# The small operations of a normalisation, made once for four tiles instead of once for each

**Profiler page.** How to read it: one execution, slowest core, us unless ns; L and a number is a source line. 1 busy time by engine, 2 the same in 40 slices (tenths; PEclk the granted TensorE clock), 3 DMA queues, 4 the chain that set the end, 5 groups by cost and what they waited for, 6 DMA issues and landing times.

```text
span 481.6 us, 8594 instructions
## 1 busy us (share of the span) xinstructions
PE 441.7 (92%) x2346; PEld 245.3 (51%) x2346; DVE 458.3 (95%) x1094; ACT 357.4 (74%) x645; POOL 371.7 (77%) x273
## 2 busy tenths in 40 slices
PE   3877788999999999999999999999999999999996
PEld 2543334555555555555555555555555555555554
DVE  3999999999999999999999999999999999999976
ACT  2473667788778787877878788787887877878861
POOL 3594867777798787778887777888787779878883
PEclk9598999999999999999999999999999999999999
DMA  7700022121222221122222121222212121111112
GB/s 215 243 1 0 1 89 88 45 88 46 87 88 87 87 69 62 61 70 87 87 87 87 44 82 49 87 87 87 87 53 78 47 84 44 45 44 46 44 46 88
DMA packets 36290, 35.08 MB, mean 73 GB/s; under 512 B 2224, under 2 KB 36272, under 8 KB 36272
## 3 DMA queue, kind: packets, MB, share of 16 engines
q1 hardware_dynamic: 36272, 34.87, 21.8%
HBM read 18.09 MB, written 16.78 MB: 72 GB/s over the span
## 4 chain that ended last, share of the span: by engine, by line
DVE 65%; issue 24%; PE 6%; DVEq 3%; DMA 1%; SPq 0%; POOLq 0%; ACT 0%
DVE w_sum L1009 10%; DVE pooled L1014 8%; DVE z_lo L943 8%; DVE bn L956 8%; DVE zero_bank L1050 7%; DVE xs L1045 7%; DVE d_lo L950 3%; DVE zero_bank L963 2%; PE product L380 2%; PE product L381 2%; PE product L382 2%; DVEq L251 1%; DMA w_nat<-in_L_ffn_weight 1%; DVE z L1077 1%; DVE attn L1022 1%
## 5 line engine op out<-in xcount | busy, mean ns | idle before, releaser
L380 PE MATMUL product<-z_hi,w_hi 128*128 128x512 f16 x384 | 146.3, 381 | 7.6 <-DVE z_lo L943 3.1
L381 PE MATMUL product<-z_lo,w_hi 128*128 128x512 f16 x384 | 146.0, 380 | 0.0
L382 PE MATMUL product<-z_hi,w_lo 128*128 128x512 f16 x384 | 145.9, 380 | 0.0
L809 POOL TENSOR_TENSOR pooled_in<-keys_w,w_sum_inv 128x512 f32<-128x512 f32 x64 | 81.5, 1273 | 61.3 <-ACT w_sum_inv L626 56.9
L798 POOL TENSOR_TENSOR keys_w<-keys,w 128x512 f32<-128x512 f32 x64 | 81.3, 1270 | 16.2 <-ACT keys L614 16.2
L786 POOL TENSOR_TENSOR both<-attn,ffn 128x512 f32<-128x512 f32 x63 | 79.9, 1270 | 12.2 <-issue 5.0
L1009 DVE TENSOR_TENSOR_SCAN w_sum<-w,zero_bank 128x512 f32<-128x512 f32 x64 | 77.6, 1212 | 2.1 <-ACT w L608 0.5
L1014 DVE TENSOR_TENSOR_SCAN pooled<-pooled_in,zero_bank 128x512 f32<-128x512 f32 x64 | 75.9, 1186 | 2.0 <-POOL pooled_in L809 2.0
L653 ACT ACTIVATE ffn<-product,b_col,row_dn 128x512 f32<-128x512 f32 x63 | 49.0, 777 | 27.7 <-PE product L382 26.0
L608 ACT ACTIVATE w<-product,att_bias,att_scale 128x512 f32<-128x512 f32 x64 | 49.8, 778 | 26.4 <-PE product L382 24.9
L635 ACT ACTIVATE z<-xs,z_bias,rs 128x256 f32 (+1 forms) x120 | 64.8, 589 | 3.4 <-DVE z_bias L997 3.4
(11 more groups left out here) (95 smaller groups left out, 759.0 us busy)
## 6 DMA issues: line engine op xcount, KB each, us to landing
xs<-in_L_attn_hidden_states SPq DMA_DIRECT2D x32, 512.0 KB, 3.4
result<-xs SPq DMA_DIRECT2D x31, 512.0 KB, 2.8
result<-xs SPq DMA_DIRECT2D x2, 256.0 KB, 2.4
wka_nat<-in_L_attn_Wka SPq DMA_DIRECT2D x1, 256.0 KB, 2.7
w_nat<-in_L_attn_Wk SPq DMA_DIRECT2D x1, 256.0 KB, 3.1
w_nat<-in_L_ffn_weight SPq DMA_DIRECT2D x1, 256.0 KB, 6.2
w_nat<-in_L_attn_Wv SPq DMA_DIRECT2D x1, 256.0 KB, 6.4
gamma_row<-in_L_attn_gamma SPq DMA_DIRECT2D x1, 128.0 KB, 4.8
```

The costliest lines, as they stand in the source:

```text
L380: pe.matmul(bank[:], w_hi[m][:, f, rows], hi[:, f, :], start=(f == 0), stop=False)
L381: pe.matmul(bank[:], w_hi[m][:, f, rows], lo[:, f, :], start=False, stop=False)
L382: last = pe.matmul(bank[:], w_lo[m][:, f, rows], hi[:, f, :], start=False, stop=(f == H - 1))
L809: pool.tensor_tensor(pooled_in[:, i, h], keys_w[:, i, h], w_sum_inv[:, i, h], ALU.mult).then_inc(pin_done, 1)
```

**Timings so far.**

- time, median of three: 483.89 us (483.13 to 484.07)
- profiled execution: time, span: 483.38 us, 481.6 us
- busy: TensorE, VectorE, ScalarE, GpSimd: 92%, 95%, 74%, 77% of the span
- the chain that ended last: VectorE 65%, issue 24%, TensorE 6%
- `bn_stats` (L956): 128 operations, 410 ns each
- four `bn_aggr` of a tile (L963): 0.36 us together, in the timeline
- store of a tile, issue to landing: 2.8 us, median
- load of a tile, issue to landing: 3.4 us, median
- the sync queue's stores in mid-span: issued at 244.90, 258.92 and 272.97 us

**Reference program.**

```python
def _layernorm(x, eps=1e-05):
    m = mean(x, -1); v = var(x, -1)
    return (x - m) / sqrt(v + eps)

def attn(h):                        # h = layer_norm(xn) * gamma + beta
    keys = h @ Wk.T + bk
    values = h @ Wv.T + bv
    w = exp((keys @ Wka.T + bka) / sqrt(256))
    w = w / cumsum(w, axis=1)
    return cumsum(w * keys, axis=1) * values

def ffn(xn):                        # both operands quantised, blocks of 32
    scales = max(abs(blocks)) / 7.5
    xd = nearest_on_grid(blocks / scales) * scales
    return xd @ wd.T + bias

out = x + attn(xn) + ffn(xn)        # xn = _layernorm(x)
```

**Modification.** The buffers of the statistics and coefficients hold four tiles instead of two. From step 2 on, the nine small operations of VectorE and the two of ScalarE are made in every fourth step only (2, 6, ..., 26), over the coefficients of tiles n+2 to n+5 at once, so that an operation has 16 or 32 elements in a row instead of 4 or 8. In steps -2, -1 and 0 they are made for tile 0, for tile 1, and for tiles 2 and 3. The statistics are taken for tile n+5 in step n instead of n+2; to get ahead, steps 0, 1 and 2 each take those of two tiles. The ring still has eight slots and the loads are as before. The loop has five turns instead of six.

```diff
 Z_RING = 4
+GROUP = 4
+AHEAD = 5
...
-    TURNS = (B - 4 - LOOP0) // UNROLL
+    TURNS = (B - AHEAD - 2 - LOOP0) // UNROLL
...
-        mean_var = small(16, 2, J, 2)
-        half_rad = small(32, 2, 2, J)
-        rs_t = small(48, 2, 2, J)
-        z_root = small(64, 2, J)
-        amax = small(128, 2, J, D // BLK)
-        grid_unit = small(192, 2, J, D // BLK)
+        mean_var = small(16, GROUP, J, 2)
+        half_rad = small(64, 2, GROUP, J)
+        rs_t = small(96, 2, GROUP, J)
+        z_root = small(128, GROUP, J)
+        amax = small(192, 2, J, D // BLK)
+        grid_unit = small(256, 2, J, D // BLK)
...
-        bn = sb("bn", [P, 2, J, 6])
-        rad_ln = sb("rad_ln", [P, 2, 2, J])
-        rad = sb("rad", [P, 2, 2, J])
-        rs_guess = sb("rs_guess", [P, 2, 2, J])
-        rs = sb("rs", [P, 2, 2, J])
-        z_bias = sb("z_bias", [P, 2, J])
-        z_gain = sb("z_gain", [P, 2, J])
+        bn = sb("bn", [P, GROUP, J, 6])
+        rad_ln = sb("rad_ln", [P, 2, GROUP, J])
+        rad = sb("rad", [P, 2, GROUP, J])
+        rs_guess = sb("rs_guess", [P, 2, GROUP, J])
+        rs = sb("rs", [P, 2, GROUP, J])
+        z_bias = sb("z_bias", [P, GROUP, J])
+        z_gain = sb("z_gain", [P, GROUP, J])
...
+        def grouped(k):
+
+            if k in (FIRST, -1):
+                return k + 2, k + 3
+            if k == 0:
+                return 2, 4
+            return (0, GROUP) if k > 0 and k % GROUP == 2 else None
+
+        def groups_before(n, k):
+
+            return k + 2 if k <= 0 else (n - 2) // GROUP + 3
...
                         if j == 0:
-                            wait(act, z_coef, n + 2)
+                            wait(act, z_coef, n + 2 if k < 1 else (n + 1) // GROUP + 3)
                             wait(act, zt_done, 2 * (n - 1) + 2)
                             wait(act, q_done, n)
                         ins = act.activation(z[:, i, j], xs[:, (n + 1) % X_RING, j], ACT.Identity,
-                                             bias=z_bias[:, i, j:j + 1], scale=rs[:, i, 1, j:j + 1])
+                                             bias=z_bias[:, (k + 1) % GROUP, j:j + 1], scale=rs[:, 1, (k + 1) % GROUP, j:j + 1])
                         if j == J - 1:
                             ins.then_inc(z_done, 1)
 
 
                 def guess():
 
-                    if runs(n, 2):
-                        wait(act, rad_step, 2 * (n + 2) + 2)
-                        act.activation(rad_ln[:, k % 2], rad[:, k % 2], ACT.Ln).then_inc(lnr_done, 1)
-                        wait(act, lnr_done, n + 3)
-                        act.activation(rs_guess[:, k % 2], rad_ln[:, k % 2], ACT.Exp, scale=-0.5).then_inc(guess_done, 1)
+                    if grouped(k) and runs(n, 2):
+                        lo, hi = grouped(k)
+                        c = groups_before(n, k)
+                        wait(act, rad_step, 2 * c + 2)
+                        act.activation(rad_ln[:, :, lo:hi], rad[:, :, lo:hi], ACT.Ln).then_inc(lnr_done, 1)
+                        wait(act, lnr_done, c + 1)
+                        act.activation(rs_guess[:, :, lo:hi], rad_ln[:, :, lo:hi], ACT.Exp, scale=-0.5).then_inc(guess_done, 1)
...
-                def tile_stats(j):
-                    if runs(n, 2):
-                        if j == 0:
-                            wait(dve, x_in[(k + 2) % UNROLL], 16 * ((n + 2) // UNROLL) + 16)
-                        dve.bn_stats(bn[:, i2, j, :], xs[:, (n + 2) % X_RING, j]).then_inc(bn_done, 1)
-
-                def tile_mean_var():
-                    if runs(n, 2):
-                        if k <= 1:
-                            wait(dve, bn_done, bn_counted)
-                        for j in range(J):
-                            dve.bn_aggr(mean_var[:, i2, j, :], bn[:, i2, j, :]).then_inc(aggr_done, 1)
+                def tile_stats(t=None):
+
+                    if t is None and not runs(n, AHEAD):
+                        return
+                    q, r = (t, t) if t is not None else (n + AHEAD, (k + AHEAD) % GROUP)
+                    wait(dve, x_in[r % UNROLL], 16 * (q // UNROLL) + 16)
+                    for j in range(J):
+                        dve.bn_stats(bn[:, r % GROUP, j, :], xs[:, q % X_RING, j]).then_inc(bn_done, 1)
+
+                def tile_mean_var(t=None):
+                    if t is None and not runs(n, AHEAD):
+                        return
+                    q, r = (t, t) if t is not None else (n + AHEAD, (k + AHEAD) % GROUP)
+                    if t is not None:
+                        wait(dve, bn_done, J * (q + 1))
+                    for j in range(J):
+                        dve.bn_aggr(mean_var[:, r % GROUP, j, :], bn[:, r % GROUP, j, :]).then_inc(aggr_done, 1)
 
                 def radicand(which):
-                    if runs(n, 2):
+                    if grouped(k) and runs(n, 2):
+                        lo, hi = grouped(k)
+                        c = groups_before(n, k)
                         if which == 0:
-                            wait(dve, aggr_done, bn_counted)
-                            wait(dve, lnr_done, n + 1)
-                            dve.tensor_scalar(rad[:, i2, 0, :], mean_var[:, i2, :, 1], LN_EPS, None, ALU.add).then_inc(rad_step, 1)
+                            wait(dve, aggr_done, J * (k + 3 if k < 0 else 4 if k == 0 else n + AHEAD + 1))
+                            wait(dve, lnr_done, c)
+                            dve.tensor_scalar(rad[:, 0, lo:hi], mean_var[:, lo:hi, :, 1], LN_EPS, None, ALU.add).then_inc(rad_step, 1)
                         else:
-                            dve.tensor_scalar(rad[:, i2, 1, :], mean_var[:, i2, :, 1], 1.0 + LN_EPS, LN_EPS * LN_EPS,
+                            dve.tensor_scalar(rad[:, 1, lo:hi], mean_var[:, lo:hi, :, 1], 1.0 + LN_EPS, LN_EPS * LN_EPS,
                                               ALU.mult, ALU.add).then_inc(rad_step, 1)
 
                 def halve():
-                    if runs(n, 2):
-                        wait(dve, rad_step, 2 * (n + 3))
-                        dve.tensor_scalar(half_rad[:, i2], rad[:, i2], -0.5, None, ALU.mult).then_inc(half_done, 1)
-
-                def refine(s, off=1):
-
-
-                    if runs(n, off):
-                        i = (k + off) % 2
-                        g = rs_guess[:, i]
+                    if grouped(k) and runs(n, 2):
+                        lo, hi = grouped(k)
+                        wait(dve, rad_step, 2 * groups_before(n, k) + 2)
+                        dve.tensor_scalar(half_rad[:, :, lo:hi], rad[:, :, lo:hi], -0.5, None, ALU.mult).then_inc(half_done, 1)
+
+                def refine(s, back=0):
+
+                    if grouped(k - back) and runs(n - back, 2):
+                        lo, hi = grouped(k - back)
+                        c = groups_before(n - back, k - back)
+                        g = rs_guess[:, :, lo:hi]
+                        t = rs_t[:, :, lo:hi]
                         if s == 0:
-                            wait(dve, guess_done, n + off + 1)
-                            wait(dve, half_done, n + off + 1)
-                            ins = dve.tensor_tensor(rs_t[:, i], half_rad[:, i], g, ALU.mult)
+                            wait(dve, guess_done, c + 1)
+                            wait(dve, half_done, c + 1)
+                            ins = dve.tensor_tensor(t, half_rad[:, :, lo:hi], g, ALU.mult)
                         else:
-                            wait(dve, rs_step, 5 * (n + off) + s)
+                            wait(dve, rs_step, 5 * c + s)
                         if s == 1:
-                            ins = dve.tensor_tensor(rs_t[:, i], rs_t[:, i], g, ALU.mult)
+                            ins = dve.tensor_tensor(t, t, g, ALU.mult)
                         if s == 2:
-                            ins = dve.scalar_tensor_tensor(rs[:, i], rs_t[:, i], 1.5, g, ALU.add, ALU.mult)
+                            ins = dve.scalar_tensor_tensor(rs[:, :, lo:hi], t, 1.5, g, ALU.add, ALU.mult)
                         if s == 3:
-                            dve.scalar_tensor_tensor(z_bias[:, i], mean_var[:, i, :, 0], -1.0, rs[:, i, 1, :],
+                            dve.scalar_tensor_tensor(z_bias[:, lo:hi], mean_var[:, lo:hi, :, 0], -1.0, rs[:, 1, lo:hi],
                                                      ALU.mult, ALU.mult).then_inc(z_coef, 1)
-                            ins = dve.scalar_tensor_tensor(z_root[:, i], half_rad[:, i, 1, :], -2.0, rs[:, i, 1, :], ALU.mult, ALU.mult)
+                            ins = dve.scalar_tensor_tensor(z_root[:, lo:hi], half_rad[:, 1, lo:hi], -2.0, rs[:, 1, lo:hi], ALU.mult, ALU.mult)
                         if s == 4:
-                            ins = dve.tensor_tensor(z_gain[:, i], z_root[:, i], rs[:, i, 0, :], ALU.mult)
+                            ins = dve.tensor_tensor(z_gain[:, lo:hi], z_root[:, lo:hi], rs[:, 0, lo:hi], ALU.mult)
                         ins.then_inc(rs_step, 1)
 
                 def sum_weights(h):
```

(76 more changed lines are left out.)

**Predicted.** VectorE was taken to bound the steady steps, with TensorE's 13.1 us taking over without the small operations. Steps 3 to 26 -15.4, end -2.7, start +4.4 gave -13.7 us: 470.5 us, between 466.5 and 476.

**Outcome.** The kernel now needs 4.0% less time.

The changed kernel takes 464.25 us (median of four, 463.78 to 464.55) against 483.57 us for the kernel before on the same chip (median of four, 483.13 to 484.07). The ratio is 0.960, with a 95% interval of 0.958 to 0.962. The spans of the two profiled executions are 19.6 us apart.

What follows compares the result with a forecast made beforehand.

Steps and rivals of the forecast that it cites:

- VectorE's gain: Steady steps: VectorE, which bounds them, is freed of nine small operations (1.05 us); steps 3 to 26 take 15.4 us less.
- TensorE as a limit of each step: Steady steps without the group: TensorE's 72 operations keep a step from being shorter than about 13.1 us; 13.15 us set.
- ScalarE's relief: Guesses: what ScalarE loses there is off the path; no gain counted.
- what a set costs: Small operations on VectorE: about 0.12 us each, nine cost 1.05 us a step.
- the length of a step before: Steady steps of the kernel before: 14.03 us, the distance between stores; 337 us for steps 3 to 26.
- the price of the start: Steps 0 to 2: three more tiles of statistics, 5.3 us less 0.9 for step 1's small operations, 4.4 us added.
- the end: Steps 27 to 29, without statistics: they run at TensorE's 13.1 us instead of 14.03, 2.7 us less.
- The strongest way to the other side: Steps' loads: if stores and loads took 2 us longer together, statistics would wait 0.7 us a step, 17 us; 487 us.

**Why the prediction was wrong: VectorE's gain held, TensorE as a limit of each step did not.**

**The main cause.** VectorE makes its operations back to back in the steady steps. Nine of them in each step were small ones, which turn the variances of a tile into the coefficients of the two norms, with a guess of the inverse root from ScalarE between them. The change makes them for a group of four tiles in every fourth step, and so takes the nine, 1.05 us, out of three steps in four. Four steps took 55.73 us before and take 52.57 now, 3.16 us less, which is three times 1.05. With the small operations made for each tile again but the statistics still five tiles ahead, the kernel took 482.94 us, as before (483.57 us); with groups of two tiles instead of four it took 467.15 us and four steps 53.60 us, 2.13 less, twice 1.07. Putting ScalarE's two guess operations back in every step without a group changed nothing (463.97 us, against 464.25). So the gain is VectorE's time, and neither the earlier coefficients nor ScalarE's relief.

**Right: what a set costs.** The forecast read 0.37 and 0.34 us for three operations each and made 1.05 us of nine. That held within a few hundredths. Also right was that a set made for four tiles at once costs hardly more: two views of VectorE between 150 and 400 us show it, first of the kernel before, then of the changed one (mean ns after the busy time):

```profile
L978 DVE TENSOR_SCALAR zero_bank<-rad 128x8 f32<-128x8 f32 x18 | 3.1, 170 | 0.6
...
L970 DVE TENSOR_SCALAR rad<-zero_bank 128x4 f32<-128x4 f32 x18 | 2.7, 151 | 0.0
```

```profile
L1000 DVE TENSOR_SCALAR zero_bank<-rad 128x32 f32<-128x32 f32 x5 | 1.0, 195 | 0.2
...
L991 DVE TENSOR_SCALAR rad<-zero_bank 128x16 f32<-128x16 f32 x5 | 0.8, 165 | 0.0
```

Four times the elements cost 14 to 25 ns on 151 to 170. The Trainium skill says in "VectorE: DVE Perf Modes", section "The TRN2 errata", that VectorE's operations carry a fixed cost per instruction beside the part that grows with the elements, and in its "Rules for kernel authors" that one should cut the number of operations. The traces agree with both.

**Wrong: TensorE as a limit of each single step.** The forecast said that without the small operations TensorE's 13.1 us takes over, so that a step can't be shorter; it set 13.15 us for 18 steps without the group and 14.1 for the six with it, 321 us for steps 3 to 26. They took 315.0. This is the step that failed. It was wrong in two ways. The size was read by counting operations in a stretch that did not begin and end with a step. A step near the end of the changed kernel, cut at its start, is 12.98 us long with TensorE busy throughout, and with statistics and small operations left out altogether from step 3 on, four steps took 51.92 us, 12.98 each, and the kernel 458.78 us. And the limit was applied to each step, though it holds only for the mean. The steps without a group are 12.75 to 12.92 us long, shorter than TensorE's own 12.98: TensorE falls behind, by 0.3 us over two such steps in which it was never idle, and makes it good in the 14.04 us of the group's step, where it was busy without a gap and made 81 operations instead of 73 or 74. What counts is the mean over four steps, 13.14 us for VectorE against 12.98 for TensorE, so VectorE still sets the time and every microsecond taken from it came out whole. By estimate the size is 3.1 us of what was set too high (18 steps at 13.15 instead of 12.98), and the limit on each step 2.5 us (18 at 12.98 instead of 12.84, the mean of 12.86, 12.92 and 12.75).

A smaller slip went the other way: the forecast took 14.03 us as the length of a step before, from two neighbouring distances of the stores; the four kinds of step are 13.84, 13.84, 14.00 and 14.06 us, 13.93 in the mean, so steps 3 to 26 took 334.4 us before and not 337. The two together are 4.0 us too little gain. By the traces, whose spans are 19.6 us apart, 5.9 us were missed: these 4.0 and 3.2 at the start, less 1.3 at the end.

**Wrong: the price of the start.** The changed kernel has the statistics of three more tiles to take in steps 0 to 2. The forecast added 4.4 us for them, as "VectorE has no idle time either". Measured at the start of step 3 it was 1.2 us. Three things make up the 3.2 us:
- VectorE's busy time in step 0 is partly waiting, 1.1 us. The step took 18.35 us instead of 17.92, 0.43 more for 1.56 us of work. Near its end VectorE normalises with four operations, and each that has GpSimd at work beside it ends about 0.15 us after GpSimd's operation; alone one takes 0.40 us. The four took 5.97 us before and 4.78 us in the changed kernel, where the added work makes them start later in GpSimd's row of operations. On such a row the Trainium skill says in "SBUF — State Buffer", section "Who interferes with whom", that VectorE's `tensor_scalar` can take a form that needs the port pair it shares with GpSimd, and that whichever comes second is then blocked for the whole instruction. The traces fit that, but no run here took GpSimd's work away. Steps 1 and 2 hide nothing: they took 2.09 us more together, and two tiles of statistics less one set of small operations are 2.07.
- The first running sum of step 0 starts at 26.63 us in the trace of the kernel before and at 25.33 in that of the changed one, with the same work on every engine up to there. In all seven traces it lies between 25.33 and 26.63. So 1.3 us of the difference is scatter between executions.
- The work was mis-sized by 0.8 us: 1.40 and 0.36 us are times of operations with others before and behind, while in a row four more `bn_stats` add 1.30 us and four more `bn_aggr` 0.26, so a tile adds 1.56 us, not 1.76; and the small operations that step 1 loses are worth 1.05 us, not 0.9.

With the statistics of one tile taken a second time in step 0 of the kernel before, that step took 17.38 us instead of 17.92 and the four operations 3.87. About 1 us of this belongs to another cause: GpSimd waited 0.57 us for ScalarE there, at a granted clock of TensorE of 0.62 between 34 and 38 us, where it was 1.00 in the kernel before.

**Smaller than forecast: the end.** Steps 27 to 29, which have no statistics left, were to win 2.7 us; from step 27 to the end 1.4 us came. The steps did fall to 12.36, 12.98 and 12.98 us from 13.84, 13.83 and 12.40. The kernel before had its own short steps at the end (12.40 and 12.43 us, against 12.98 now), which the forecast left out of its account.

**The strongest way to the other side happened once.** The statistics were feared to wait for their load, 0.7 us a step and 17 us in all if stores and loads took 2 us longer. Near 297 us of the trace the load has landed about 0.9 us before the statistics start (1.3 was forecast). Of steps 3 to 26 one shows a wait for a load, of 0.96 us, where that load was issued 5.0 us after the store in front of it instead of 3.0; a trace of the kernel with ScalarE's two operations put back has a wait of 0.9 us in the same place.

**What to carry to other kernels.**

Where an engine works back to back, many tiny operations (here of up to 32 elements in a row) cost by their number and hardly by their elements, so making them once for several tiles is worth the distance between their starts, times the sets dropped; two tiles gave 16.4 of the 19.3 us that four gave, with less to bring forward at the start. A second engine close behind is a limit on the mean over a cycle of steps, not on each step: compare the means over the whole cycle, and read that engine's own length from a stretch cut at the start of a step in which it is never idle. Busy time can hide a wait: if the same operation has very different lengths, look at what ends together with it before all added work is priced in full.

**What the runs showed of the hardware.**

- The small VectorE operations, of 4 to 32 elements per partition, take 148 to 195 ns in the mean and stand 0.11 to 0.13 us apart, in the mean of three; four times the elements add 10 to 27 ns.
- A TensorE busy without a gap makes a step of 48 products of 512 columns and 24 transposes in 12.98 us, at a granted clock of 1.00.
- Four `tensor_scalar` of 128x256 f32 on VectorE took between 3.83 and 5.97 us. One alone takes 0.40 us; one with GpSimd at work beside it ended about 0.15 us after GpSimd's operation, and took up to 2.07 us.
- In the first 46 us the granted clock of TensorE falls at different times in different executions (0.57 between 34 and 38 us in one, 0.59 between 42 and 46 us in another, 1.00 throughout in a third after 26 us), and the start differs by up to 1.3 us from one execution to the next.
